# Graph network kernel: another order of SyncE's loads and stores in the last loop

### Which function is being tuned?

```python
def _L3_gnn_ref(x, edge_index, W_in, b_in, W_msg, W_ih, b_ih, W_hh, b_hh, W_out, b_out):
    h = x @ W_in.T + b_in
    m = h @ W_msg
    agg = jax.ops.segment_sum(m[src], dst, num_segments=n_nodes)
    gi = agg @ W_ih.T + b_ih
    gh = h @ W_hh.T + b_hh
    i_r, i_z, i_n = jnp.split(gi, 3, axis=-1)
    h_r, h_z, h_n = jnp.split(gh, 3, axis=-1)
    r = jax.nn.sigmoid(i_r + h_r)
    z = jax.nn.sigmoid(i_z + h_z)
    n = jnp.tanh(i_n + r * h_n)
    h_new = (1.0 - z) * n + z * h
    return h_new @ W_out.T + b_out
...
    h = jnp.maximum(_layernorm(x, axis=-1), 0.0)
    x = x + _L3_gnn_ref(h, edge_index, ...)
```

### What was edited?

SyncE's part of the last loop is written as one loop over i = 0 to 5. Its body issues the load of h for step i+1, then the load of x for step i+1, then the store of y of step i. In the kernel before, the body for i = 1 to 5 issues the load of h for step i+1, the store of y of step i-1, and then the load of x for step i+1; the first two loads of x go out ahead of the loop. The load of x now also waits for GpSimd's addition to the x before it (`x_biased`), and no longer for the landing of the load before it (`x_in4`). `y_out` starts with a credit of 16, so that the first wait for it passes.

```diff
             sp.dma_start(deg_all, deg_dram[:, 0:NPAD].to_broadcast([P, NPAD])).then_inc(sem("deg_row_in"), 16)
-            def load_x(i):
-                sp.wait_ge(sem("x_in4"), i * 16)
-                sp.sem_inc(sem("passed"), 1)
-                sp.dma_start(xs2[:, bass.ds((i % 2) * W, W)].rearrange("p (b d) -> p b d", d=D),
-                             rows_of(x_dram, i)).then_inc(sem("x_in4"), 16)
-
             sp.dma_start(xs2[:, 0:W].rearrange("p (b d) -> p b d", d=D), rows_of(x_dram, 0)).then_inc(sem("x_in4"), 16)
-            load_x(1)
             sp.wait_ge(sem("agg_done"), 3)
 
             def store_y(i):
@@
                 sp.dma_start(rows_of(out, i), xs2[:, bass.ds((i % 2) * W, W)].rearrange("p (b d) -> p b d", d=D)
                              ).then_inc(sem("y_out"), 16)
 
-            def load_h(i):
-                sp.wait_ge(sem("hT"), i + NS)
+            sp.sem_inc(sem("y_out"), 16)
+            with sp.Fori(0, NS - 1) as i:
+
+                sp.wait_ge(sem("hT"), i + NS + 1)
+                sp.dma_start(hs[:], rows_of(rows_dram, i + 1)).then_inc(sem("h_in4"), 16)
+
+                sp.wait_ge(sem("y_out"), i * 16 + 16)
                 sp.sem_inc(sem("passed"), 1)
-                sp.dma_start(hs[:], rows_of(rows_dram, i)).then_inc(sem("h_in4"), 16)
-
-            load_h(1)
-            with sp.Fori(1, NS - 1) as i:
-                load_h(i + 1)
-                store_y(i - 1)
-                sp.wait_ge(sem("y_out"), i * 16)
-                sp.sem_inc(sem("passed"), 1)
-                load_x(i + 1)
-            store_y(NS - 2)
+                sp.wait_ge(sem("x_biased"), i + 1)
+                sp.dma_start(xs2[:, bass.ds(((i + 1) % 2) * W, W)].rearrange("p (b d) -> p b d", d=D),
+                             rows_of(x_dram, i + 1)).then_inc(sem("x_in4"), 16)
+                store_y(i)
             store_y(NS - 1)
-            sp.wait_ge(sem("y_out"), 16 * NS)
+            sp.wait_ge(sem("y_out"), 16 * NS + 16)
```

### What does the profiler show before the change?

One profiled execution on the slowest core, in us unless ns is written; L12 is line 12 of the kernel. 1 busy time (PEld: TensorE's weight loads), 2 busy tenths in 40 slices (PEclk: granted clock), 3 DMA queues, 4 the chain that ended last, 5 costly groups with the idle time before them and its releaser, 6 DMA issues.

```text
span 2228.1 us, 62806 instructions
## 1 busy us (share of the span) xinstructions
PE 1964.8 (88%) x22393; PEld 1777.9 (80%) x22393; DVE 1541.3 (69%) x3176; ACT 1215.2 (55%) x3140; POOL 138.6 (6%) x120
## 2 busy tenths in 40 slices
PE   1159999999999999999998999999988218999997
PEld 1159999999999999999996777778878217888854
DVE  8588888888888888888875666668863781000066
ACT  5756666666666666666655888888866210000043
POOL 5600000000000000000000000000000530000011
PEclk7579999999999999999999999999999558999999
DMA  8412222222222122122124433335851338888822
GB/s 232 129 38 97 93 78 97 85 86 97 75 96 97 71 99 98 71 98 99 71 101 169 137 141 126 125 125 195 319 211 42 97 108 337 301 301 300 271 71 74
DMA packets 184477, 304.09 MB, mean 136 GB/s; under 512 B 12641, under 2 KB 135958, under 8 KB 184174
## 3 DMA queue, kind: packets, MB, share of 16 engines
q1 hardware_dynamic: 180506, 290.74, 37.5%
q0 software_dynamic: 3904, 12.50, 1.9%
HBM read 202.70 MB, written 100.48 MB: 136 GB/s over the span
## 4 chain that ended last, share of the span: by engine, by line
PE 81%; DVE 7%; ACT 4%; issue 3%; DMA 2%; DVEq 2%; POOL 1%; ACTq 0%; POOLq 0%; SPq 0%
PE ps L834 24%; PE ps L934 23%; PE ps L823 10%; PE ps L817 6%; PE ps L918 6%; PE ps L904 3%; PE ps L1066 2%; DVE hT_s L1527 1%; PE ps L976 1%; POOL edge_area L660 1%; ACT edge_area L1202 1%; DMA hs<-node_rows 1%; PE ps L984 1%; ACT edge_area L1155 1%; DVE carry L1577 1%
## 5 line engine op out<-in xcount | busy, mean ns | idle before, releaser
L1202 ACT CAST edge_area<-ps 128x392 f16<-128x392 f32 x784 | 407.2, 519 | 393.2 <-PE ps L817 393.2
L834 PE MATMUL ps<-big,rows_area 128*128 128x128 f32 x4802 | 576.9, 277 | 0.0
L834 PEld LDWEIGHTS ps<-big,rows_area 128*128 128x128 f32 x4802 | 551.9, 192 | 0.0
L1208 ACT COPY big<-ps 128x392 f32<-128x392 f32 x784 | 416.8, 532 | 0.7 <-PE ps L823 0.5
L823 PE MATMUL ps<-edge_area 128*128 128x98 f16 x6272 | 416.7, 208 | 0.0
L1673 DVE TENSOR_TENSOR edge_area<-lo_pair,carry 128x1024 f16<-128x1024 f16 x392 | 269.6, 688 | 129.0 <-PE ps L823 125.3
L823 PEld LDWEIGHTS ps<-edge_area 128*128 128x128 f16 x6272 | 331.7, 97 | 0.0
L817 PE MATMUL ps<-edge_area 128*128 128x98 f16 x3136 | 276.3, 209 | 17.6 <-DVE edge_area L1679 11.0
L934 PE MATMUL ps<-big,rows_area 128*128 128x256 f16 (+1 forms) x2450 | 264.6, 272 | 25.5 <-DMA big<-edge_counts 25.5
L934 PEld LDWEIGHTS ps<-big,rows_area 128*128 128x128 f16 x2450 | 236.8, 98 | 53.5 <-DMA big<-edge_counts 25.8
L934 PE MATMUL ps<-big,agg 128*128 128x256 f16 (+1 forms) x2450 | 279.4, 272 | 0.0
(11 more groups left out here) (248 smaller groups left out, 1825.2 us busy)
## 6 DMA issues: line engine op xcount, KB each, us to landing
big<-edge_counts SPq DMA_DIRECT2D x336, 448.0 KB, 4.7
edge_counts<-edge_area SPq DMA_DIRECT2D x49, 1568.0 KB, 5.6
hs<-node_rows POOLq DMA_DIRECT2D x14, 448.0 KB, 4.3
edge_area<-x_stream SPq DMA_DIRECT2D x14, 448.0 KB, 3.8
node_rows<-rows_area SPq DMA_DIRECT2D x1, 3136.0 KB, 13.2
agg_s<-node_rows SPq DMA_DIRECT2D x49, 64.0 KB, 4.9
agg_s<-in_x SPq DMA_DIRECT2D x49, 64.0 KB, 1.8
x_stream<-agg_s SPq DMA_DIRECT2D x49, 64.0 KB, 1.5
```

What stands on the lines that cost most here:

```text
L834: last = mm(p_sum, h0[:, n, :], w32[:, par, n, :], start=(n == 0), stop=(n == NB - 1))
L1202: nc.scalar.copy(store_slot[:, par, :, cols], p_count[s % 2]).then_inc(sem("count_taken"), 1)
L1208: nc.scalar.copy(w32[:, par, :, cols], p_weight[s % 4]).then_inc(sem("weight_taken"), 1)
```

### What were the times without the change?

| what | value |
|---|---|
| time, median of 3 runs | 2229.48 us (2227.1 to 2229.74) |
| the profiled execution: its time, its span | 2229.74 us, 2228.1 us |
| TensorE busy over the span | 1964.8 us, 88% |
| VectorE, ScalarE busy | 1541.3 us (69%), 1215.2 us (55%) |
| chain that ended last, share of TensorE | 81% |
| the last loop, from its first transposes | 2113.52 us to the end of the span |

### Did it help?

Slower: a run takes 1.3% more time than it did.

| | before | changed |
|---|---|---|
| time, median | 2229.07 us | 2258.27 us (2256.4 to 2259.93, 4 runs) |
| the profiled execution: its time, its span | 2229.74 us, 2228.1 us | 2261.03 us, 2259.4 us |

The ratio is 1.0132, with a 95% interval of 1.0118 to 1.0146: 29.2 us slower.

A forecast was written before the change was run, and what follows sets the result against it. The prediction took the last loop, seven steps of about 14.4 us, as bound by TensorE. It added a 3.8 us stall in each of five steps: 2229.5 + 19.0 = 2248.5 us, range 2243 to 2254.

The forecast's parts named there:

- the late h load: Last loop: loads 2 to 6 of hs go out behind the addition and store of y, landing about 2158.8 against transposes ready at 2155.00.
- what the change removes: Last loop: what is removed was claimed to cost nothing on the path; no size beyond that.
- The pause: Last loop, TensorE before its transposes: a stall of 3.8 us waiting for hs in each of five steps, 19.0 us.
- A lower clock: TensorE after the new pauses: lower granted clock, together with store and load contention adding up to 1 us a step.
- upper side: Last loop: DMA contention and a lower granted clock after the pauses add up to 1 us a step, giving 2254 us.
- Contention of the store with the load behind it: Last loop: 448 KB store slows the load directly behind it; with a lower clock, up to 1 us a step.
- Slack of VectorE: Last loop: GpSimd's addition slides onto other VectorE instructions, but VectorE gets the same 3.8 us of slack.
- the x load of step 1: Last loop: its start moves by about 2.5 us once, off the path.
- nothing in the loop waits for a load: Last loop before the change: hs lands about 7 us before its transposes want it, so no load is waited for.

### Why the forecast had the mechanism right and the size too small

**The main cause.** SyncE issues the load of the next rows h behind the store of y, and that store has to wait for VectorE's addition late in the step. TensorE then stands idle for 3.6 us in each of five steps until the rows land (18.0 us in total), and the idle time lowers its granted clock from 1.00 to 0.50 for the transposes and the product that follow: with TensorE kept at work in these pauses, the changed kernel took 2248.4 us instead of 2258.3, and the clock stayed at 1.00. With just these two issues swapped in the kernel before, it took 2258.8 us instead of 2229.5; with them put back in the changed kernel, it took 2229.3. About 19 us of the 29 are the pause, about 10 us are the clock.

**That the late h load is what matters: right.** The forecast said that what the change removes is off the path, and that the order of load and store is not. The chain of waits after the change runs through exactly the parts forecast: addition, store issue, load issue, landing, transposes.

**The pause: right in place, number and size.** It was put at 3.8 us (1.0 us from the store's issue to the load's, 4.1 us to landing, less the time that TensorE still works), in five steps, 19.0 us. Measured were 0.94 us, a median of 4.1 us, and waits of TensorE for `hs` of 18.0 us over five steps. The kernel in which TensorE was kept at work through the pauses had the pause without the slow clock, and took 2248.4 us: 18.9 us above the 2229.5 us of the kernel before, timed together with it, where the sum of 2229.5 + 19.0 gave 2248.5. That the two meet within 0.1 us is in part chance: in the profiled execution of that kernel one load of h took 5.28 us to land where the median is 4.1, so 1.2 us of its 18.9 come from that load, and in another pause the added matmuls ended only after the rows had landed.

**The price of the clock behind a pause: mis-sized, and this is the step that failed.** The sum took the rest of each step at the durations of a trace in which TensorE never paused, and so had the clock at 1.00. A lower clock stood in the forecast only as part of an upper side of up to 1 us a step. It was the ordinary case, in all five steps, at about 2.3 us each:

- the transposes held the chain for 1.77 us, against 1.00 us behind a wait for `hs` with the pauses filled (and 0.78 us in the kernel before, where they followed other matmuls without a wait): 0.77 us for the clock, 0.2 us for the wait;
- the product behind them took 3.21, 3.27, 3.22, 3.36 and 3.27 us instead of 1.77 us, on average 1.5 us more;
- 5 x (0.77 + 1.5) = 11.3 us for the clock by the rows. Filling the pauses gained 9.9 us. The long landing of 5.28 us is 1.2 us of the difference, and the rows of the changed kernel come from an execution 2.8 us above its median.

With 2.3 us a step in the sum, it would have been 2229.5 + 5 x (3.8 + 2.3) = 2260.0 us, within 2 us of the 2258.3 measured; without it the forecast fell 10 us short, and the time lay above its range of 2243 to 2254.

A size for the term could have been had from the rows of before, by taking the slow clock to last for the transposes and the product: at a granted clock of 0.50, which is 1.2 GHz of TensorE's 2.4, their 0.78 and 1.77 us double, an estimate of 2.55 us more a step. That it lasts no longer, those rows don't show; in the changed kernel the clock was back at 1.00 behind the product. The Trainium skill, "TensorE: Matmul & The Clock Gate", section "HAM oscillation — how this bites in real kernels", describes a loop whose bursts of matmuls are parted by waits for a DMA, and in which each burst starts at the half rate again. By that rule every step behind a late `hs` starts slow; the trace agrees, with a granted clock of 0.50 through the transposes behind each of the five pauses. With only the two issues swapped in the kernel before, four of five did so; behind the first, of 3.42 us, the transposes still ran at 1.00 in 0.98 us, and the product took 3.33 us.

**Contention of the store with the load behind it: not seen.** It was the other part of the upper side. The load took a median of 4.1 us to land behind the store, and 4.0 us in the kernel before.

**Slack of VectorE.** The forecast had GpSimd's addition slide onto other instructions of VectorE and cost nothing. GpSimd's addition in the step shown ran from 2168.58 to 2170.66, and VectorE's instruction beside it took 1.71 us instead of 1.09 us; the chain of waits of that step contains neither. The forecast had the x load of step 1 start about 2.5 us later; against the first transposes it started 2.8 us later. This and the wait for the addition cost nothing: with them kept and only the h load put back, the ratio to the kernel before was 0.9999. One reading was too wide: the forecast said that nothing in the loop waits for a load. That holds for TensorE; GpSimd's addition waited for x five times from 2120 us on in the kernel before (75.4 us of idle time), off the path.

### What carries over to other kernels?

In an engine that issues several DMAs in program order, put the load whose user is next ahead of every wait for a result that comes late in the step: here a store waiting for VectorE held back a load whose buffer had been free for 14.5 us (2147.4 to 2161.9). When a change puts a pause on TensorE's path, price two things: the pause, and the work behind it at the lower of the two clocks, since it takes the durations of a never-idle trace no longer. To part them, fill the pause with matmuls that nobody reads: what the kernel gains by it is the clock's share, as long as the added matmuls end before the data lands.

### What did the runs show of the hardware that was not expected?

In the changed kernel pauses of 3.31 to 3.81 us (18.0 us in five), each behind more than 10 us of unbroken matmuls at a clock of 1.00, were enough for the granted clock to be 0.50 when the work went on, five times out of five. With only the load and the store swapped in the kernel before, it was so behind four of five pauses (3.36 to 3.69 us); behind the remaining one, of 3.42 us, the clock fell only after the transposes. Matmuls that nobody reads, 3.51 us of them in each of those pauses, kept it at 1.00 and made the kernel 9.9 us faster, though in one of them TensorE was still idle for 1.47 us.
